# Edge attributes projected and turned beside the sort of a four-layer graph kernel

## The chip, the cores and the metric

The kernel runs on one core of a Trainium2 chip. The metric is the device time of one execution in microseconds (us); the median of three executions stands for the kernel. The profile is of one further execution.

## The reference

Four graph layers over 100,000 nodes with 64 features and 50,000 edges that are sorted by destination. Only the second and the third use edge attributes:

```python
# second layer (GATv2), edge_attr: 50000 x 16
e = (edge_attr @ W_e).reshape(-1, HEADS, C)
g = leaky_relu(xl[src] + xr[dst] + e, 0.2)
...
# third layer, edge_attr: 50000 x 18; s = source, t = destination
qe = q[s] * scale + (edge_attr @ q_rpe_w + q_rpe_b).reshape(e, H, D)
ke = k[t] + (edge_attr @ k_rpe_w + k_rpe_b).reshape(e, H, D)
ve = v[t] + (edge_attr @ v_rpe_w + v_rpe_b).reshape(e, H, VD)
compat = einsum('ehd,ehd->eh', qe, ke)
```

The first layer is a graph attention with a tanh, the fourth a relational convolution with a gated unit. All is in float32.

## The kernel before

Edges are worked in 98 chunks of 512 (`CE`), four tiles of 128. The program is a row of stages, each a block in which every engine has its own instruction list, written out by hand; engines meet by semaphores alone. `slots` runs a body over all chunks with lags: `k2` in a body is the chunk two behind the newest, so one body holds work of several chunks, in the order in which the code has it. `hold` is a wait with a no-op behind it. All ordinary loads and stores go through SyncE's queue (SP), in the order of its list; gathers and scatters by index go through GpSimd (POOL).

**Setup and sort** (`prep_lists`, with `tables_start` beside it). The edges' source keys are sorted by a bitonic network of 136 levels. In a level DVE compares and selects keys (L453 to L455), ACT copies the payload (L368), and DVE selects the payload after that copy (L459, L460). 18 times the layout changes, and PE transposes keys and payload (L489). Beside it, in every second level, DVE makes half of a piece of the node table (L1222), SP loads and stores that table (L1233, L1236), and POOL gathers source rows in 376 instructions (L1248). The block ends when all engines have ended.

**First stage** (`conv_gat`): the first layer.

**Second stage** (`conv_gatv2`). DVE's list is a chain of sweeps and elementwise operations; its first sweep in a chunk is L1580. The 16 attributes of an edge are loaded as rows (L1099), turned by PE (L1111) into the bank of the norm's variance, copied by ACT (L1116) and used by a matmul (L1645).

**Third stage** (`conv_edges`): the destination half of the third layer. SP loads, for each chunk, `eo1` rows, the flags `keep`, two saved feature tiles and the attribute rows, and stores `x2e` and `vc_rows`. POOL gathers rows of `eo1` by the position of the edge's source. PE turns the rows (`p_oT`, L1878), DVE sweeps them (L1803) and forms `z` (L1815), ACT applies Gelu, DVE adds (L1799); PE centres (L800), takes the variance (L808) and projects, two matmuls to a tile:

```python
pe.matmul(p_qkv[k.u][:, at], hT[k.u][:, at], c.w_qkv[:], start=True, stop=False)
ins = pe.matmul(p_qkv[k.u][:, at], ea.T[k.u][0:ATTR + 1, at], c.w_rpe[:], start=False, stop=True)
```

(L1843, L1844). The 18 attributes with a column of ones are turned by PE (L1111) and copied by DVE (L1827). ACT evicts the projection in two parts (L1767, L1768); DVE multiplies q and k and adds up.

Stages four to seven (source half of the third layer, two parts of the fourth, the last pass over nodes) have no part in the change.

Of the kernel before, what the change touches and what calls it, by code (L numbers as in the profile page):

```python
# [31 lines left out]
P = 128  # L32
D = 64
# [11 lines left out]
SIGMOID_SET = 2  # L45
GELU_SET = 10
# [266 lines left out]
def prep_lists(nc, c, s, src, dst, weight, etype, dram, beside):  # L313
# [4 lines left out]
    beside_act, beside_sync, beside_pool, row_piece = beside  # L318
    with Scope(nc, "sort") as r:
# [17 lines left out]
        with nc.Block() as block:  # L337
# [145 lines left out]
            def _(pe):  # L483
# [13 lines left out]
                for m, (k, j) in enumerate(levels):  # L497
                    need = "T" if j < 7 else "A"
                    if need != layout:
# [4 lines left out]
                        layout = need  # L504
                for _ in range(2):
# [5 lines left out]
def setup_tiles(c):  # L511
# [13 lines left out]
    c.w_rpe = sc.sb("w_rpe", [19, P])  # L525
# [15 lines left out]
def setup(nc, c, w, lists):  # L541
# [4 lines left out]
    with Scope(nc, "setup") as s:  # L546
# [11 lines left out]
        with nc.Block() as block:  # L558
# [38 lines left out]
            def _(sp):  # L597
# [28 lines left out]
                ld(c.w_rpe[1:19, 0:32], w["L2_gnn_q_rpe_w"])  # L626
                ld(c.w_rpe[1:19, 32:64], w["L2_gnn_k_rpe_w"])
                ld(c.w_rpe[1:19, 64:128], w["L2_gnn_v_rpe_w"])
# [16 lines left out]
            def _(dve):  # L645
# [20 lines left out]
                step(dve.tensor_tensor(c.w_rpe[0:1, :], brow[:, 0, :], brow[:, 1, :], ALU.add))  # L666
# [410 lines left out]
class EdgeAttr:  # L1077


    def __init__(self, s, table, width, ones, p=None, both=False):  # L1080
        self.table, self.w, self.ones = table, width, ones
        self.rows = [s.sb(f"ea{u}", [P, TPC, 32]) for u in range(2)]
        self.T = [s.sb(f"eaT{u}", [32, CE]) for u in range(2 if both else 1)]
        self.p = p or s.ps("p_ea", (32, CE))
        self.loaded = [s.sem(f"ea_loaded{u}") for u in range(2)]
        self.turned, self.ready, self.cleared = s.sem("ea_turned"), s.sem("ea_ready"), s.sem("ea_cleared")

    def clear(self, eng):
        for u in range(2):
            eng.memset(self.rows[u][:], 1.0).then_inc(self.cleared, 1)  # L1090

    def load(self, sp, c, k):
        if k.first:
            sp.wait_ge(self.cleared, 2)
        else:
            hold(sp, self.turned, k.n - 2)
        at = slice(self.ones, self.ones + self.w)
        if not k.last:
            sp.dma_start(self.rows[k.u][:, :, at], edge_rows(self.table, k)).then_inc(self.loaded[k.u], 16)  # L1099
            return  # L1100

        base = (c.NCH - 1) * CE
# [1549 lines left out]
```

## Time and profile before

| | us |
|---|---|
| median of 3 runs (6151.63 to 6160.91) | 6151.65 |
| profiled execution, its own time | 6170.26 |
| its span | 6168.4 |
| PE busy | 4119.7 (67%) |
| DVE busy | 4687.1 (76%) |
| ACT busy | 3269.8 (53%) |
| POOL busy | 4298.7 (70%) |

The span runs from the first to the last instruction of one execution. Busy time is a mean over stages with different limits, so the rows below are taken stage by stage. PE is TensorE, PEld its weight loads, DVE VectorE, ACT ScalarE, POOL GpSimd, SP SyncE. Names are those of the program, without buffer numbers, and L12 is line 12 of the kernel; the first three stages share the prefix `l_`. "Granted clock" is TensorE's, 1.00 for 2.4 GHz and 0.50 for 1.2 GHz.

### The profile page before, as it was taken

Reading aid. Unit: us, or ns where it says so; the run is one execution under the profiler, and the core shown is the slowest. Engines: PE = TensorE matmul, PEld = TensorE weight load, DVE = VectorE, ACT = ScalarE, POOL = GpSimd, SP = SyncE. Lnnn points to the kernel's source line nnn. Section 1 sums busy time; section 2 is a strip of 40 time slices with the busy share of each in tenths; the row PEclk is TensorE's granted clock in tenths of the full one; section 3 lists DMA queues with packets and bytes.
Section 4 is the critical chain, followed back from the end, with each engine's and each line's share of the span. In section 5 each row is a group of like instructions: output and inputs, shape, how many; then the busy total and the mean of one; then the engine's idle time right before and its main releaser. Section 6 shows DMA issues by size and latency. Waiting matters only on the chain. (4 is left out here: it accounts for less than half of the span.)

```text
span 6168.4 us, 85901 instructions
## 1 busy us (share of the span) xinstructions
PE 4119.7 (67%) x15111; PEld 2141.9 (35%) x15111; DVE 4687.1 (76%) x9072; ACT 3269.8 (53%) x5658; POOL 4298.7 (70%) x4877
## 2 busy tenths in 40 slices
PE   0102666555699997999977877775999677777500
PEld 0001222222244444666643333333444344444300
DVE  6887999999699997666656666666998676666577
ACT  1112555555477776778877777775666233333200
POOL 6777777777666664555547777776886677777743
PEclk9999999955799998999988888887999788888755
DMA  3442333333466666999944444443433333333387
GB/s 110 138 147 79 88 86 86 86 86 83 112 173 171 173 173 132 185 186 183 187 120 125 121 123 126 125 120 76 95 95 87 61 71 70 70 68 70 75 335 313
DMA packets 949963, 773.07 MB, mean 125 GB/s; under 512 B 661199, under 2 KB 727708, under 8 KB 945875
## 3 DMA queue, kind: packets, MB, share of 16 engines
q1 hardware_dynamic: 817197, 613.52, 34.2%
q0 software_dynamic: 125504, 131.83, 13.7%
q10 hardware_dynamic: 7174, 26.80, 1.1%
q14 instruction: 64, 0.52, 0.0%
q8 instruction: 24, 0.39, 0.0%
HBM read 472.43 MB, written 310.28 MB: 127 GB/s over the span
## 5 line engine op out<-in xcount | busy, mean ns | idle before, releaser
L224 ACT ACT_TABLE_LOAD x511 | 655.6, 1283 | 78.9 <-PEq L337 27.1
L1008 POOL DMA_INDIRECT l_rows<-x,l_num x392 | 446.4, 1139 | 148.4 <-issue 93.3
L1008 POOL DMA_INDIRECT l_rows<-eo,l_num x392 | 385.9, 985 | 148.2 <-issue 96.4
L1044 POOL DMA_INDIRECT m<-l2s_out,l2s_snum x392 | 390.6, 996 | 140.3 <-issue 99.3
L1008 POOL DMA_INDIRECT l3a_rows<-m,l3a_num x392 | 412.0, 1051 | 106.3 <-issue 89.6
L1044 POOL DMA_INDIRECT xg<-l3b_out,l3b_snum x392 | 395.8, 1010 | 113.3 <-issue 89.2
L1044 POOL DMA_INDIRECT x<-l_out,l_snum x392 | 391.9, 1000 | 107.0 <-issue 92.0
L1248 POOL DMA_INDIRECT pre_src_rows<-in_x,all_idx_src x376 | 378.8, 1008 | 123.4 <-issue 123.4
L1008 POOL DMA_INDIRECT l_rows<-in_x,l_num x392 | 387.9, 990 | 106.6 <-issue 92.6
L1008 POOL DMA_INDIRECT l3b_rows<-g_rows,l3b_num x392 | 387.3, 988 | 106.2 <-issue 92.0
L1008 POOL DMA_INDIRECT l2s_rows<-vc_rows,l2s_num x392 | 386.8, 987 | 106.3 <-issue 98.8
L927 DVE TENSOR_TENSOR_SCAN l2s_sums<-l2s_p_carried,l2s_sums,l2s_ex 128x512 f32<-128x512 f32 x97 | 124.4, 1283 | 287.8 <-ACT l2s_p_carried L918 287.8
L2509 PE MATMUL l3b_p_gate<-all_w_gate,l3b_acc 128*128 128x256 f32 x784 | 303.0, 554 | 36.3 <-DVEq L2467 35.1
L1441 PE MATMUL l_p_hT<-all_ident,l_h 128*128 128x128 f32 x392 | 109.3, 434 | 295.8 <-DVE l_h L755 295.8
L368 ACT ACTIVATE prep_pay<-prep_pay 128x512 f32<-128x512 f32 x136 | 85.7, 630 | 394.4 <-DVEq L452 394.4
L489 PE MATMUL prep_ptk<-all_ident,prep_key 128*128 128x128 f32 x72 | 20.1, 434 | 402.8 <-DVEq L438 402.8
L2501 PE MATMUL l3b_p<-all_ident,l3b_hm 128*128 128x128 f32 x392 | 122.1, 337 | 235.7 <-DVEq L2460 235.7
L1803 DVE TENSOR_TENSOR_SCAN l_p_oT<-l_keep,l_end_T,l_p_oT 64x512 f32<-64x512 f32 x98 | 127.5, 1301 | 198.7 <-PE l_p_oT L1878 152.7
L2560 POOL TENSOR_TENSOR dl_min<-dl_min,all_shift 128x1600 f32<-128x1600 f32 x32 | 125.2, 3912 | 185.4 <-DMA dl_min<-m 185.4
L2509 PEld LDWEIGHTS l3b_p_gate<-all_w_gate,l3b_acc 128*128 128x128 f32 x784 | 216.3, 290 | 105.8 <-issue 63.0
L1444 PE MATMUL l_p_score<-l_hT,all_w_att 128*128 128x512 f32 x196 | 200.5, 1126 | 76.2 <-ACT l_hT L1348 76.2
L2428 ACT ACTIVATE l3b_h<-l3b_p 128x512 f32<-128x512 f32 x98 | 58.5, 597 | 344.7 <-PE l3b_p L2502 344.7
(419 smaller groups left out, 13692.8 us busy)
## 6 DMA issues: line engine op xcount, KB each, us to landing
l_far<-far_d SPq DMA_DIRECT2D x196, 256.0 KB, 3.6
xg<-l2s_bg_row SPq DMA_DIRECT2D x97, 512.0 KB
dl_xin<-xg SPq DMA_DIRECT2D x31, 1600.0 KB, 10.4
l2s_bg_x<-x SPq DMA_DIRECT2D x97, 260.0 KB, 2.9
x<-ts_row SPq DMA_DIRECT2D x31, 812.5 KB, 4.5
l_keep<-keep_d SPq DMA_DIRECT2D x196, 128.0 KB, 6.8
xs<-l_xT SPq DMA_DIRECT2D x98, 256.0 KB
hs<-l_hT SPq DMA_DIRECT2D x98, 256.0 KB, 3.2
```

Of the source, the lines that this page charges most:

```text
L224: act.add_instruction(mybir.InstLoadActFuncSet(name=nc.get_next_instruction_name(), ins=[], outs=[], act_func_set_id=which))
L368: act.activation(pay[(n + 1) % 2][:], pay[n % 2][:], ACT.Copy).then_inc(pay_copied, 1)
L927: dve.tensor_tensor_scan(self.sums[k.u][:], self.carried(), self.ex[:, 1, :], 0.0 if k.start else self.sums[1 - k.u][:, CE - 1:CE], ALU.mu ...
L1008: pool.indirect_dma_start(self.buf[k.q][:, j, at:at + w], None, table, bass.IndirectOffsetOnAxis(ap=self.num[k.q][:, m, j:j + 1], axis=0)) ...
L1044: pool.indirect_dma_start(self.table, bass.IndirectOffsetOnAxis(ap=self.num[k.q][:, j:j + 1], axis=0), self.out[k.q][:, j, 0:self.cols], N ...
L1248: pool.indirect_dma_start(c.src_rows[:, t, :], None, x, bass.IndirectOffsetOnAxis(ap=c.idx_src[:, t:t + 1], axis=0)).then_inc(c.src_gather ...
L1441: ins = pe.transpose(p_hT[:, j * P:(j + 1) * P], h[:, j, :], c.ident[:])
L1444: pe.matmul(p_score[:], c.w_att0[:], hT[:], start=True, stop=True).then_inc(m["scored"], 1)
L1803: swept = step(dve.tensor_tensor_scan(p_oT[D:P, ::-1], keep[k1.q][D:P, ::-1], p_oT[D:P, ::-1], end_T[D:P, bass.ds(k1.i, 1)], ALU.mult, ALU ...
L2501: pe.transpose(p_01[:, cols], hm[:, j, 0:P], c.ident[:])
L2509: ins = pe.matmul(p_gates[:, j, :], acc[k1.u][:, j * P:(j + 1) * P], c.w_gate[:], start=True, stop=True)
L2560: pool.tensor_tensor(min_[k.u][:], min_[k.u][:], over_rows(c.shift3[0:NP, :], NR), ALU.add).then_inc(pool_done, 1)
```

## The change

The attributes leave the second and the third stage. A new class `Attrs` works beside the sort: in three of every four levels it takes one chunk, loads its 16 and 18 attributes side by side into rows of 64 (a column of ones ahead of the 18), turns the rows on PE, copies the turn on ACT, projects the 18 with `w_rpe` on PE, evicts the projection on ACT, and stores the turned 16 (`eaT`) and the projection (`rpe`) in device memory. The biases, q's, k's and v's among them, are in that projection. SP's list beside the sort is written anew so that attribute transfers and those of the node table alternate; POOL clears the row buffers first.

The second stage loads `eaT` as it is. In the third, PE's second matmul and its turn go, DVE adds the stored projection to `p_qkv` in one operation and writes q, k, v and the products into one tile `out`; ACT's two evictions and DVE's copy of the turn go. `p_oT` gets a second PSUM buffer.

```diff
@@ prep_lists: ACT, in each level n
                     act.activation(pay[(n + 1) % 2][:], pay[n % 2][:], ACT.Copy).then_inc(pay_copied, 1)
+                    i = Attrs.at_level(n)
+                    if i is not None:
+                        attrs.evict(act, i - 1)
+                        attrs.copy_out(act, i)
@@ prep_lists: PE, in each level m, behind a change of layout
+                    i = Attrs.at_level(m)
+                    if i is not None:
+                        attrs.project(pe, c, i - 1)
+                        attrs.turn(pe, c, i)
@@ tables_start: SP
+        for i in range(2):
+            fetch(i)
+        for i in range(3):
+            attrs.load(sp, c, i)
+        for n in range(2 * pieces + 8):
+            i = Attrs.at_level(n)
+            if i is not None:
+                attrs.load(sp, c, i + 3)
+                attrs.store(sp, i - 2)
+            elif n < 2 * pieces:
+                keep(n // 4)
+                fetch(n // 4 + 2)
+        attrs.done(sp)
@@ tables_start: POOL, ahead of its gathers
+        attrs.clear(pool)
@@ new class Attrs
+    def at_level(n):
+        return None if n % 4 == 3 else n // 4 * 3 + n % 4
+    def clear(self, pool):
+        for q in range(4):
+            pool.memset(self.rows[q][:], 0.0).then_inc(self.cleared, 1)
+        pool.wait_ge(self.cleared, 4)
+        for q in range(4):
+            pool.memset(self.rows[q][:, :, AT18:AT18 + 1], 1.0).then_inc(self.cleared, 1)
+    def load(self, sp, c, i):
...
+        for table, at, w in ((self.ea16, 0, 16), (self.ea18, AT18 + 1, 18)):
+            sp.dma_start(self.rows[q][:, 0:tiles, at:at + w],
+                         table[i * CE:i * CE + tiles * P, :].rearrange("(j p) f -> p j f", p=P)).then_inc(self.loaded[q], 16)
+    def store(self, sp, i):
...
+        sp.wait_ge(self.copied, i + 1)
+        sp.dma_start(self.eaT[i * 16:(i + 1) * 16, :], self.T[q][0:16, :]).then_inc(self.T_saved[q], 16)
+        sp.wait_ge(self.evicted, i + 1)
+        sp.dma_start(self.rpe[i * P:(i + 1) * P, :], self.out[q][:]).then_inc(self.out_saved[q], 16)
+    def turn(self, pe, c, i):
...
+        for j in range(TPC):
+            ins = pe.transpose(self.p_T[u][:, j * P:(j + 1) * P], self.rows[q][:, j, :], c.ident[:])
+        ins.then_inc(self.turned, 1)
+    def project(self, pe, c, i):
...
+        pe.wait_ge(self.copied, i + 1)
+        for j in range(TPC):
+            at = slice(j * P, (j + 1) * P)
+            ins = pe.matmul(self.p_out[u][:, at], self.T[q][AT18:AT18 + 19, at], c.w_rpe[AT18:AT18 + 19, :], start=True, stop=True)
+        ins.then_inc(self.projected, 1)
+    def copy_out(self, act, i):
...
+        act.wait_ge(self.turned, i + 1)
+        act.activation(self.T[q][:], self.p_T[u][:], ACT.Copy).then_inc(self.copied, 1)
+    def evict(self, act, i):
...
+        act.wait_ge(self.projected, i + 1)
+        act.activation(self.out[q][:], self.p_out[u][:], ACT.Copy).then_inc(self.evicted, 1)
@@ conv_gatv2
                     if k1:
-                        ea.load(sp, c, k1)
+                        if not k1.round:
+                            hold(sp, m["g_summed"], k1.n - 4)
+                        sp.dma_start(ea[k1.q][:], eaT[bass.ds(k1.i * 16, 16), :]).then_inc(ea_loaded[k1.q], 16)
...
-                    if k2:
-                        ea.copy_out(act, k2.n)
...
-                        hold(pe, ea.ready, k3.n)
+                        hold(pe, ea_loaded[k3.q], 16 * (k3.r + 1))
...
-                        hold(pe, norm.logged, k2.n)
-                        ea.turn(pe, c, k2)
@@ conv_edges: SP
-                    if k1:
-                        ea.load(sp, c, k1)
+                    if k2:
+                        if not k2.round:
+                            hold(sp, m["qkv_out"], k2.n - 4)
+                        sp.dma_start(edge[k2.q][:].rearrange("p j f -> p (j f)"), feature_rows(rpe, k2)).then_inc(edge_loaded[k2.q], 16)
@@ conv_edges: ACT
-                        act.activation(qk[k5.u][:], v[:, :, 0:D], ACT.Copy)
-                        act.activation(vc[k5.q][:, :, 0:D], v[:, :, D:P], ACT.Copy).then_inc(m["qkv_out"], 1)
@@ conv_edges: DVE, behind the reduction of chunk k5 and ahead of the rows of chunk k3
+                    if k4:
+                        if not k4.round:
+                            dve.wait_ge(vc_saved[k4.q], 16 * k4.r)
+                        dve.wait_ge(edge_loaded[k4.q], 16 * (k4.r + 1))
+                        dve.wait_ge(m["qkv_done"], k4.n)
+                        dve.tensor_tensor(out[k4.q][:, :, 0:2 * D], p_qkv[k4.u][:].rearrange("p (j f) -> p j f", j=TPC), edge[k4.q][:], ALU.add
+                                          ).then_inc(m["qkv_out"], 1)
...
-                        dve.wait_ge(ea.turned, k3.n)
-                        dve.tensor_copy(ea.T[k3.u][:], ea.p[:]).then_inc(ea.ready, 1)
@@ conv_edges: PE
-                        pe.matmul(p_qkv[k.u][:, at], hT[k.u][:, at], c.w_qkv[:], start=True, stop=False)
-                        ins = pe.matmul(p_qkv[k.u][:, at], ea.T[k.u][0:ATTR + 1, at], c.w_rpe[:], start=False, stop=True)
+                        ins = pe.matmul(p_qkv[k.u][:, at], hT[k.u][:, at], c.w_qkv[:], start=True, stop=True)
...
-                        ea.turn(pe, c, k2)
...
-                        if k1:
-                            hold(pe, m["z_ready"], k1.n)
+                        if not k0.first:
+                            hold(pe, m["z_ready"], k0.n - 2)
...
-                            ins = pe.transpose(p_oT[:, j * P:(j + 1) * P], rows.buf[k0.q][:, j, :], c.ident[:])
+                            ins = pe.transpose(p_oT[k0.u][:, j * P:(j + 1) * P], rows.buf[k0.q][:, j, :], c.ident[:])
```

## Rows read from the trace of the kernel before

**Rows 1.** Windows: sort, second and third stage; busy us, granted clock, DMA share, GB/s.

```profile
74.00:530.00 456.00, 35.44 (x144) 28.23 (x144) 383.76 (x810) 85.22 (x136) 343.75 (x340) 1.00 0.43 135
1620.00:2380.00 760.00, 698.29 (x2873) 334.35 (x2872) 737.98 (x1342) 549.43 (x1061) 446.29 (x467) 1.00 0.65 170
2430.00:3110.00 680.00, 641.92 (x3002) 426.98 (x2999) 463.31 (x748) 540.31 (x749) 384.35 (x465) 0.93 0.96 184
```

**Rows 2.** Source lines: ns min/median/max, first and last start, of the two sweeps.

```profile
L1580 DVE TENSOR_TENSOR_SCAN l_xT<-l_keep,l_end_T,l_p_xT x98: 1281/1283/1287, 1605.3 to 2360.1; 64x512 f32<-64x512 f32 x98
L1803 DVE TENSOR_TENSOR_SCAN l_p_oT<-l_keep,l_end_T,l_p_oT x98: 1300/1301/1304, 2416.4 to 3117.7; 64x512 f32<-64x512 f32 x98
```

**Rows 3.** Timeline of PE, third stage, full clock: start, us, line, operation.

```profile
2785.02 1.02 PE L800 MATMUL l_n_p_cen<-l_x,all_w_center 128*128 128x512 f32 x2
...
2786.19 0.48 PE L1844 MATMUL l_p_qkv<-all_w_rpe,l_eaT 19*128 19x128 f32 x2
2786.61 0.49 PE L1843 MATMUL l_p_qkv<-all_w_qkv,l_hT 128*128 128x128 f32 x2
...
2790.45 0.60 PE L1111 MATMUL l_p_ea<-all_ident,l_ea 128*32 128x128 f32 x4
2790.89 0.60 PE L1878 MATMUL l_p_oT<-all_ident,l_rows 128*128 128x128 f32 x4
2791.33 1.02 PE L800 MATMUL l_n_p_cen<-l_x,all_w_center 128*128 128x512 f32 x2
```

**Rows 4.** DMA queues, third stage (2430:3110): packets, MB, share of 16 engines.

```profile
q1 hardware_dynamic: 227905, 112.97, 64.5%
q0 software_dynamic: 12013, 12.31, 31.2%
```

**Rows 5.** Lines, third stage: busy, mean ns, idle before and its releasers.

```profile
L1803 DVE TENSOR_TENSOR_SCAN l_p_oT<-l_keep,l_end_T,l_p_oT 64x512 f32<-64x512 f32 x94 | 122.3, 1301 | 187.7 <-PE l_p_oT L1878 141.7 <-DMA l_keep<-keep_d 46.0
L1815 DVE SCALAR_TENSOR_TENSOR l_z<-l_p_oT,all_scale1T,l_h 128x512 f32<-128x512 f32 x94 | 70.5, 750 | 3.2 <-DVE l_p_oT L1803 0.2
L1827 DVE COPY l_eaT<-l_p_ea 32x512 f32<-32x512 f32 x94 | 62.9, 669 | 0.0
```

**Rows 6.** Timeline of PE, third stage, half clock.

```profile
2768.03 0.79 PE L1844 MATMUL l_p_qkv<-all_w_rpe,l_eaT 19*128 19x128 f32 x2
2768.76 0.80 PE L1843 MATMUL l_p_qkv<-all_w_qkv,l_hT 128*128 128x128 f32 x2
```

**Rows 7.** DMA queue of SP, sort (74:530).

```profile
q1 hardware_dynamic: 9268, 50.23, 31.4%
```

**Rows 8.** Timeline of the sort: levels with and without a table piece, and a turn.

```profile
286.25 0.63 ACT L368 ACTIVATE prep_pay<-prep_pay 128x512 f32<-128x512 f32 x1 [1.54 <-DVEq L452]
286.30 0.43 DVE L453 TENSOR_TENSOR sort_swap<-prep_key 128x256 int32<-128x256 f32 x1
...
289.34 0.42 DVE L453 TENSOR_TENSOR sort_swap<-prep_key 128x256 int32<-128x256 f32 x1
...
291.50 0.43 DVE L453 TENSOR_TENSOR sort_swap<-prep_key 128x256 int32<-128x256 f32 x1
...
297.80 1.11 PE L489 MATMUL prep_ptk<-all_ident,prep_key 128*128 128x128 f32 x4 [20.56 <-DVEq L438]
```

**Rows 9.** Timeline of the sort's end.

```profile
546.77 0.94 POOL L1248 DMA_INDIRECT pre_src_rows<-in_x,all_idx_src  x1 [0.30 <-issue]
...
552.04 0.61 POOL L1265 COPY l_fill_m<-all_zero_rows 128x512 f32<-128x512 f32 x1 [4.33 <-POOLq L337]
552.05 0.42 DVE L740 TENSOR_REDUCE l_n_mean<-pre_src_rows 128x4 f32<-128x256 f32 x1 [8.49 <-PEq L337]
```

**Rows 10.** Windows as in rows 1: first and fourth stage.

```profile
1400.00:1500.00 100.00, 58.69 (x114) 21.17 (x114) 92.47 (x190) 54.90 (x127) 79.10 (x97) 0.50 0.30 83
3180.00:4190.00 1010.00, 789.40 (x2864) 388.75 (x2862) 646.86 (x1151) 758.93 (x1057) 779.52 (x932) 0.83 0.43 122
```

**Rows 11.** DMA gather queue, second stage (1620:2380).

```profile
q0 software_dynamic: 12027, 12.53, 10.4%
```

More of the change, by code:

```diff
@@ L317, in prep_lists @@
     N = c.N
[L318 removed]
+    beside_act, beside_sync, beside_pool, row_piece, attrs = beside
     with Scope(nc, "sort") as r:
@@ L1074, in gather_scatter @@
         sct.done(pool, c.NCH)
[L1077 to L1102, printed above, removed]
-        tiles, rest = (c.E - base) // P, (c.E - base) % P
-        sp.dma_start(self.rows[k.u][:, 0:tiles, at],
-                     self.table[base:base + tiles * P, :].rearrange("(j p) f -> p j f", p=P)).then_inc(self.loaded[k.u], 16)
-        sp.dma_start(self.rows[k.u][0:rest, tiles, at], self.table[base + tiles * P:c.E, :]).then_inc(self.loaded[k.u], 16)
-    def turn(self, pe, c, k):
-        hold(pe, self.loaded[k.u], 16 * (k.t + 1) + (16 if k.last else 0))
-        for j in range(TPC):
-            ins = pe.transpose(self.p[0:32, j * P:(j + 1) * P], self.rows[k.u][:, j, :], c.ident[:])
-        ins.then_inc(self.turned, 1)
-    def copy_out(self, act, n):
-        act.wait_ge(self.turned, n)
-        act.activation(self.T[0][:], self.p[0:32, :], ACT.Copy).then_inc(self.ready, 1)
 class Stats:
@@ L1455, in feature_rows, with conv_gatv2 @@
     return table[bass.ds(k.i * P, P), :]
-def conv_gatv2(nc, c, dram, x1, e1, eo1, edge_attr, xs, hs):
+def conv_gatv2(nc, c, dram, x1, e1, eo1, eaT, xs, hs):
     with Scope(nc, "l1") as s:
@@ L1469, in conv_gatv2 @@
         hT = [s.sb(f"hT{q}", [P, CE]) for q in range(4)]
-        ea = EdgeAttr(s, edge_attr, 16, 0, norm.p_var)
+        ea = [s.sb(f"ea{q}", [16, CE]) for q in range(4)]
+        ea_loaded = [s.sem(f"ea_loaded{q}") for q in range(4)]
         g = s.sb("g", [P, CE])
@@ L1697, in conv_edges @@
         norm = NormT(s, "n", bufs=2)
-        ea = EdgeAttr(s, edge_attr, ATTR, 1, both=True)
+        edge = [s.sb(f"edge{q}", [P, TPC, P]) for q in range(4)]
         keep = [s.sb(f"keep{q}", [P, CE]) for q in range(4)]
-        qk = [s.sb(f"qk{u}", [P, TPC, D]) for u in range(2)]
         prod = s.sb("prod", [P, TPC, 4, 8])
-        vc = [s.sb(f"vc{q}", [P, TPC, VC]) for q in range(4)]
+        out = [s.sb(f"out{q}", [P, TPC, D + VC]) for q in range(4)]
         end_o, end_T = s.sb("end_o", [P, P]), s.sb("end_T", [P, P])
         wide = s.sb("wide", [P, 2, 2, D])
-        p_oT, p_back = s.ps("p_oT"), s.ps("p_back")
+        p_oT, p_back = [s.ps(f"p_oT{u}") for u in range(2)], s.ps("p_back")
         p_qkv = [s.ps(f"p_qkv{u}") for u in range(2)]
-        own_loaded, x1_loaded, h1_loaded, keep_loaded, vc_saved = (
-            [s.sem(f"{n}{q}") for q in range(4)] for n in ("own_loaded", "x1_loaded", "h1_loaded", "keep_loaded", "vc_saved"))
+        own_loaded, x1_loaded, h1_loaded, keep_loaded, edge_loaded, vc_saved = (
+            [s.sem(f"{n}{q}") for q in range(4)] for n in ("own_loaded", "x1_loaded", "h1_loaded", "keep_loaded", "edge_loaded", "vc_saved"))
         x2_saved = [s.sem(f"x2_saved{u}") for u in range(2)]
@@ L1802, in body @@
                         dve.wait_ge(rows.rows_free, k1.n)
-                        swept = step(dve.tensor_tensor_scan(p_oT[D:P, ::-1], keep[k1.q][D:P, ::-1], p_oT[D:P, ::-1],
+                        swept = step(dve.tensor_tensor_scan(p_oT[k1.u][D:P, ::-1], keep[k1.q][D:P, ::-1], p_oT[k1.u][D:P, ::-1],
                                                             end_T[D:P, bass.ds(k1.i, 1)], ALU.mult, ALU.add))
                     if k5:
+                        o = out[k5.q]
                         if not k5.start:
@@ L2606, in gnn @@
     x2e, vc_rows = table("x2e", (edges, 2 * D)), table("vc_rows", (edges, VC))
+    eaT, rpe = table("eaT", (c.NCH * 16, CE)), table("rpe", (c.NCH * P, CE))
     with Scope(nc, "all") as sc:
```

140 lines of the change are left out of this document (90 added, 50 removed).

## The prediction, made before the change was run

> **What bounds the kernel now.** I read the windows by stage first. Each line gives, after the length, the busy time of PE, PE's weight loads, DVE, ACT and POOL, then the granted clock and the DMA share. Three stages are touched [rows 1]. In the sort, DVE is busy for 384 of 456 us, while PE has 35 and ACT 85. In the second stage (`conv_gatv2`) DVE is busy for 738 of 760 us, 97%. In the third stage (`conv_edges`) no compute engine but PE is near full: PE has 642 of 680, DVE 463, ACT 540; but the sixteen DMA engines are at 0.96. The remaining stages see nothing of the change.
>
> The pace of the two edge stages is that of their sweeps, one for each of 98 chunks [rows 2]: (2360.1 - 1605.3)/97 = 7.78 us in the second, (3117.7 - 2416.4)/97 = 7.23 us in the third.
>
> The third stage then needs a closer look, as two limits lie on top of each other. In an undisturbed chunk at full clock PE runs without a gap from one centring matmul to the next, 2785.02 to 2791.33: 6.31 us [rows 3]. That is the compute pace, and PE sets it. Yet the mean is 7.23. The DMA queues say why [rows 4]: of 16 x 680 us of engine time, SP's queue (q1) has 64.5% and the gather queue (q0) 31.2%. With 680/7.23 = 94 chunks that is 74.6 and 36.1, together 110.7 engine-us for each chunk, or 6.92 us of all sixteen engines. DVE's sweep waits for 46.0 us on `keep`, a load, beside 141.7 us on PE [rows 5], and PE's own chunk of 6.31 us leaves the rest of the mean, 0.92 us, to loads that land late and to PE at half clock after such stalls [rows 6]. So I read the stage as DMA-bound over a long stretch, with PE the bound for a few chunks at a time.
>
> **The change, part by part.**
>
> *Second stage.* Four transposes on PE, one copy on ACT and one load of 512 small pieces for each chunk go; a load of 16 rows comes. DVE loses no instruction, and has 22 us of idle time in all. The gain is between 0 and 22 us; nothing that leaves is waited for by DVE in a steady chunk, so I take 0.
>
> *Third stage, engines.* PE loses the second matmul of each of four tiles; with its neighbour, the step from one to the next is 2786.61 - 2786.19 = 0.42 us, so 1.68 us, and the attribute turn, 2790.89 - 2790.45 = 0.44 us [rows 3]. PE's chunk falls from 6.31 to 4.2 us. ACT loses two evictions out of 540/94 = 5.75 us. DVE loses the 0.67 us copy of `eaT` and gets an add of 128x512 from PSUM and SBUF, for which the nearest row is the 0.75 us operation of the same operands [rows 5]: 463/94 = 4.93 becomes 5.0 us. The new waits of DVE (for `edge_loaded`, `vc_saved`) stand ahead of the x2 rows, the scaling and the next x2; an edge load is issued two chunks ahead of its add, so I give this wait no price of its own while the queue keeps up. The two PSUM buffers for `p_oT` let the turns run ahead of DVE. The compute pace would thus be at most 5.75 us. If compute alone set the stage, this would be worth 98 x (7.23 - 5.75) = 145 us. That is the lower end of this term.
>
> *Third stage, DMA.* The load of 512 pieces of 72 B is replaced by 128 pieces of 2 KB: 36 KB becomes 256 KB for each chunk. The price of a piece: in the sort q1 moves 9268 packets of 5420 B on average in 31.4% of 16 x 456 us [rows 7], 247 ns each, 0.0456 ns for a byte. In the third stage the mean packet takes 0.645 x 16 x 680/227905 = 30.8 ns for 496 B; 22.6 ns of that are its bytes, which leaves 8.2 ns for the packet. Then 72 B are 11.5 ns and 2 KB are 101.6 ns (an estimate from these rows). Out go 512 x 11.5 ns = 5.9, in come 128 x 101.6 ns = 13.0: +7.1 engine-us, 0.44 us for each chunk if the engines stay as full as they are, 98 x 0.44 = +43 us. If a compute side that no longer limits fills the engines entirely, the chunk takes (110.7 + 7.1)/16 = 7.36 us, +13 us. I take +20, nearer to the second, because compute is then clearly the faster side.
>
> The Trainium skill, "DMA: Bandwidth & Descriptors", section Specifications, wants pieces of 512 B and more for the full rate; by that alone the new load would be a relief, the opposite sign. The rows price the small piece at about 12 ns, so here bytes outweigh pieces; the first rival carries the other case.
>
> *Sort.* For each of 98 chunks: two loads, four turns on PE, a copy on ACT, four matmuls on PE, an eviction on ACT, two stores; three chunks in every four sorting levels. In data the sort has room: 1024 pieces of 64 and 72 B and 144 of 2 KB are 1024 x 11.5 + 144 x 101.6 = 26.4 engine-us, 98 times over 16 x 456 us is +0.36 on a share of 0.43. SP issues four transfers more for each chunk; the node table's loads queue behind them, but are issued five levels before DVE wants them. ACT does 0.63 us of payload copy in each level [rows 8]; with two more operations of at most that, 1.9 us, it fits into even a level without a table piece, 291.50 - 289.34 = 2.16 us.
>
> What may not fit is the chain between PE and ACT. The copy of one chunk's turn (0.63 us) must end before PE projects it; the turn of the next follows on PE, and only then comes the next copy, behind which ACT's payload copy of the next level waits, and for that DVE. At what clock? In the sort four transposes take 1.11 us [rows 8], in the third stage at full clock the step was 0.44 us: PE runs at half clock here, although the sort's window, which has no clock record of its own, prints 1.00. At half clock the step between tiles is 2768.76 - 2768.03 = 0.73 us [rows 6], so four are 2.9 us. The chain is 0.63 + 2.9 + 1.11 = 4.6 us at half clock, and 0.63 + 1.68 + 0.6 = 2.9 at full. Three of them against four plain levels of DVE, 2 x 3.04 + 2 x 2.16 = 10.4 us [rows 8]: 13.9 against 10.4 at half clock, 8.7 at full. There are 32 such groups; the 18 changes of layout, counted in the code, make the levels they fall into longer, so I count only half of the groups as plain: 16 x 3.5 = 56 us at half clock, none at full.
>
> Some of it is hidden: POOL's last gather starts at 546.77, and DVE idles 8.5 us before the next stage [rows 9]. POOL itself gets eight clears ahead of its 376 gathers; the nearest row is a copy of twice the largest one's size at 0.61 us [rows 9], so between 0 and 4.9 us, on the path at the sort's end; I take 2. The sort's term is then between +2 and 56 - 8 = +48 us.
>
> Which clock? A stretch of the first stage with PE 59% busy stands at half clock (1.2 GHz); the fourth stage, with PE at 78%, has a mean of 0.83, so two thirds of it at 2.4 GHz [rows 10]. The chain would keep PE (2.9 + 1.1)/4.6 = 87% busy at half clock, but 2.3/3.5 = 66% at full clock. Between these rows I take 0.4 of the time at half clock: 0.4 x 56 - 8 = 14, with POOL's part +15 us.
>
> *Sum.* 0 + 20 + 15 = +35 us. The profiled execution took 6170.26 us, the median of the runs is 6151.65, 18.6 lower; I add to the median: 6187 us. This assumes nothing about what the longer execution held.
>
> **The rivals.** *The gathers get cheap (faster).* The same four gathers cost 0.104 x 16 x 7.78 = 12.9 engine-us for each chunk in the second stage and 36.1 in the third [rows 4, 11]. If they are slow only because they interleave with small pieces, taking 512 of these away could bring them half way back, 24.5: (110.7 + 7.1 - 11.6)/16 = 6.64 us, 98 x -0.59 = -58 us; with the sort's +15, 6109 us. It decides from q0 below about 26.5 engine-us for each chunk, where the new bytes and the sort are paid. For it: the factor of 2.8 between the stages. Against it: the second stage has small pieces too (64 B), and its gathers are cheap. The Trainium skill's rule on piece size ("DMA: Bandwidth & Descriptors", Specifications) speaks for this rival.
>
> *The sort stays at half clock and the engines no fuller (slower still).* +48 + 2 + 43 = +93: 6245 us. For it: the stretch at 59% is in the stage right after the sort. Against it: the chain at 87%.
>
> *Hidden on both sides (no change).* Full clock in the sort and the engines filled: +2 + 13, less a few us at the starts of the two stages, where POOL's clears leave: about 6160 us.
>
> **How the numbers follow.** Within 0.2% (12 us) a change of this kernel can hardly be told from none. Forecast (+15 to +70): 0.42. Slower still: 0.15. No change: 0.15. Faster: 0.28. So faster 0.28, same 0.15, slower 0.57. The range is 6080 to 6245: below lie the stronger forms of the first rival, down to the 145 us, above the worst of the second, together 0.2. The forecast's own range is 6165 to 6220.
>
> **What would show it.** In the changed profile the sort should last longer by about 15 us, with DVE idle ahead of its payload selections on ACT's copy, and ACT waiting on PE's projection; transposes at 0.27 us each there mean full clock, and no cost. In the second stage the sweeps keep 7.78 us. In the third, PE's share falls to about 60%, the DMA share stays at 0.95 or above, and the sweeps come every 7.3 to 7.6 us; waits move from PE to loads. A third stage below 7.0 us with q0 below 26 engine-us for each chunk makes me wrong, as does a DMA share that falls well below 0.9.

## The result and the profile after

| | before, us | changed, us | ratio, 95% interval |
|---|---|---|---|
| median (6 runs each) | 6151.64 (6141.76 to 6160.91) | 6178.91 (6170.34 to 6185.39) | 1.0045 [1.0035, 1.0056] |
| the same two kernels in a later job | 6147.94 (9 runs) | 6184.21 (5 runs) | 1.0055 [1.0042, 1.0069] |
| span of the first profile | 6168.4 | 6176.0 | |
| span of the second profile | 6153.2 | 6186.7 | |

The change costs 27 us in the first job. The first pair of profiles shows only 7.6 us, because the profiled execution of before was a long one, 18.6 us above the median of its runs: at the last sweep of the third stage the changed kernel is 18.5 us behind, and 10.9 of these it gets back in the stages that the change does not touch. The second pair, taken in the later job, shows 33.5 us. Both pairs are read below.

The windows of the three stages touched, as in [rows 1], moved by the shift of each stage:

```profile
74.00:530.00 456.00, 330.96 (x1316) 254.22 (x1316) 378.89 (x800) 190.24 (x330) 343.55 (x338) 1.00 0.79 212
1626.00:2386.00 760.00, 656.60 (x2484) 301.19 (x2484) 737.17 (x1340) 502.36 (x963) 381.01 (x467) 0.99 0.61 170
2438.00:3128.00 690.00, 453.09 (x1862) 282.89 (x1862) 467.31 (x744) 484.77 (x561) 370.12 (x462) 0.89 1.01 212
```

PE lost 189 us of work in the third stage (641.92 to 453.09), and the stage still became longer: the DMA share went from 0.96 to 1.01. In the sort PE went from 35 to 331 us, and DMA from 0.43 to 0.79. The sweeps, as in [rows 2]:

```profile
L1664 DVE TENSOR_TENSOR_SCAN l_xT<-l_keep,l_end_T,l_p_xT x98: 1281/1283/1287, 1611.1 to 2367.3; 64x512 f32<-64x512 f32 x98
L1874 DVE TENSOR_TENSOR_SCAN l_p_oT<-l_keep,l_end_T,l_p_oT x98: 1300/1301/1302, 2424.5 to 3136.2; 64x512 f32<-64x512 f32 x98
```

The second stage begins 5.8 us later and ends 7.2 later: (2367.3 - 1611.1)/97 = 7.796 us for each chunk, 7.781 before. The third begins 8.1 later and ends 18.5 later: 7.337 us against 7.230. So 10.4 us came up in the third stage itself. Its queues, as in [rows 4]:

```profile
q1 hardware_dynamic: 193037, 133.98, 69.8%
q0 software_dynamic: 11968, 12.26, 31.0%
```

With 16 x 7.337 us for each chunk that is 81.9 engine-us (microseconds of one of the sixteen DMA engines) on SP's queue and 36.4 on the gathers', 118.3 together (74.6, 36.1 and 110.7 before).

What the new add of the stored projection (L1895) waits for in the third stage: total us, times, longest.

```profile
DVE l_out L1895 <- PE l_p_qkv L1919: 104.2, 74, 3.0
DVE l_out L1895 <- DMA vc_rows<-l_out: 49.0, 18, 5.4
```

It waits for the last projection, and for the store that must leave `out` before the tile is written again; no wait of it ends on the load of the stored projection. The sweeps' wait for `keep` fell from 46.0 us to 4.5.

The sort. First the timeline of one chunk's chain (start, us), then all of its transposes (ns min/median/max) in the first and in the second profile of the changed kernel, then DVE's wait on the chain over the whole sort (total us, times, longest), then the end of the block, as in [rows 9]:

```profile
291.96 0.59 ACT L1325 ACTIVATE ts_at_T<-ts_at_p_T 64x512 f32<-64x512 f32 x1 [0.42 <-PE ts_at_p_T L1302]
292.69 2.04 PE L1314 MATMUL ts_at_p_out<-all_w_rpe,ts_at_T 19*128 19x128 f32 x8 [0.85 <-ACT ts_at_T L1325]
293.17 0.43 DVE L464 COPY_PREDICATED prep_pay<-sort_swap,prep_pay 128x256 f32<-128x256 int32 x1 [0.39 <-ACT prep_pay L369]
294.66 1.06 PE L1302 MATMUL ts_at_p_T<-all_ident,ts_at_rows 128*64 128x128 f32 x4
295.84 0.59 ACT L1325 ACTIVATE ts_at_T<-ts_at_p_T 64x512 f32<-64x512 f32 x1 [0.42 <-PE ts_at_p_T L1302]
```

```profile
L1302 PE MATMUL ts_at_p_T<-all_ident,ts_at_rows x392: 421/421/422, 70.3 to 519.4; 128*64 128x128 f32 x196
L1302 PE MATMUL ts_at_p_T<-all_ident,ts_at_rows x392: 272/421/421, 70.3 to 519.4; 128*64 128x128 f32 x196
```

```profile
DVE prep_pay L464 <- ACT prep_pay L369: 8.2, 14, 1.2
```

```profile
551.13 0.57 DVE L400 CAST all_perm<-prep_ptk 128x392 int32<-128x392 f32 x1 [1.26 <-PE prep_ptk L494]
...
552.41 0.94 POOL L1234 DMA_INDIRECT pre_src_rows<-in_x,all_idx_src  x1 [0.30 <-issue]
...
557.70 0.42 DVE L749 TENSOR_REDUCE l_n_mean<-pre_src_rows 128x4 f32<-128x256 f32 x1 [6.01 <-PEq L338]
```

The chain goes round in 295.84 - 291.96 = 3.88 us. DVE ends at 551.70; before, it ended 8.49 us ahead of 552.05, at 543.56. So it lost 8.1 us, and its waits on ACT's payload copy are 8.2. But POOL's gathers still end last (552.41 + 0.94, after 546.77 + 0.94), and the block moved by POOL's 5.64 us alone.

The second pair of profiles shows the same places in other sizes: POOL's last gather 4.3 us later, the second stage's sweeps 3.9 later at the start and 6.5 at the end, those of the third 10.4 and 33.0. There the third stage has 22.6 us of the 33.5.

### The profile page after: what moved, and what is told of

Same layout as the page of the kernel before. It is cut to its first block and busy times, and to the rows that moved or that the text cites. A ratio compares the mean times of both kernels' runs of the same rounds, so it can differ in the third digit from the quotient of the medians.

```text
span 6176.0 us, 85001 instructions
## 1 busy us (share of the span) xinstructions
PE 4159.8 (67%) x14719; PEld 2180.9 (35%) x14719; DVE 4697.0 (76%) x9072; ACT 3268.5 (53%) x5556; POOL 4228.7 (68%) x4881
## 5 line engine op out<-in xcount | busy, mean ns | idle before, releaser
L1017 POOL DMA_INDIRECT l_rows<-x,l_num x392 | 381.2, 972 | 151.4 <-issue 95.0
L1017 POOL DMA_INDIRECT l_rows<-eo,l_num x392 | 373.8, 953 | 149.3 <-issue 95.7
L2580 PE MATMUL l3b_p_gate<-all_w_gate,l3b_acc 128*128 128x256 f32 x784 | 300.4, 550 | 35.6 <-DVEq L2538 34.5
L1314 PE MATMUL ts_at_p_out<-all_w_rpe,ts_at_T 19*128 19x128 f32 x784 | 200.7, 433 | 87.5 <-ACT ts_at_T L1325 87.5
L1528 PE MATMUL l_p_score<-l_hT,all_w_att 128*128 128x512 f32 x196 | 200.5, 1127 | 76.3 <-ACT l_hT L1432 76.3
L817 PE MATMUL l_n_p_var<-l_n_sq,all_w_mean 128*128 128x512 f32 x392 | 234.4, 681 | 24.7 <-ACT l_n_sq L813 24.6
L813 ACT ACTIVATE l_n_sq<-l_n_p_cen 128x512 f32<-128x512 f32 x196 | 117.0, 597 | 252.9 <-PE l_n_p_cen L809 252.9
```

What stands on the lines that cost most here:

```text
L813: act.activation(self.sq[:], self.of(self.p_cen, k)[:], ACT.Square).then_inc(self.squared, 1)
L817: pe.matmul(self.p_var[:], c.w_mean[:], self.sq[:], start=True, stop=True).then_inc(self.spread, 1)
L1017: pool.indirect_dma_start(self.buf[k.q][:, j, at:at + w], None, table, bass.IndirectOffsetOnAxis(ap=self.num[k.q][:, m, j:j + 1], axis=0)) ...
L1314: ins = pe.matmul(self.p_out[u][:, at], self.T[q][AT18:AT18 + 19, at], c.w_rpe[AT18:AT18 + 19, :], start=True, stop=True)
L1528: pe.matmul(p_score[:], c.w_att0[:], hT[:], start=True, stop=True).then_inc(m["scored"], 1)
L2580: ins = pe.matmul(p_gates[:, j, :], acc[k1.u][:, j * P:(j + 1) * P], c.w_gate[:], start=True, stop=True)
```

## The experiments

Ten new kernels, and the pair once more (c_before, c_after), ran in four further jobs. The kernel before took 6186.62, 6147.94, 6181.15 and 6188.13 us in them (medians), so ratios are compared, and paces within a job where there are two. One table holds the readings of the third stage: the pace from the first to the last sweep, and the engine time for each chunk of both queues, which is their share x 16 x pace.

| kernel | pace, us | q1 | q0 | sum | ratio to before |
|---|---|---|---|---|---|
| before, first profile | 7.230 | 74.6 | 36.1 | 110.7 | |
| before, second (c_before) | 7.124 | 75.7 | 35.8 | 111.5 | one run |
| changed, first | 7.337 | 81.9 | 36.4 | 118.3 | 1.0045 [1.0035, 1.0056] |
| changed, second (c_after) | 7.357 | 81.1 | 35.5 | 116.6 | 1.0055 [1.0042, 1.0069] |
| e1: sort part alone | 7.509 | 76.3 | 39.5 | 115.8 | 1.0000 [0.9988, 1.0011] |
| e5: third stage alone | 7.719 | 82.7 | 40.1 | 122.9 | 1.0024 [1.0012, 1.0035] |
| e11: before, longer tables, one row | 7.653 | 77.1 | 40.5 | 117.7 | 1.0001 [0.9986, 1.0016] |
| e4: before, 128 rows | 6.284 | 74.8 | 12.4 | 87.2 | 0.9817 [0.9801, 0.9833] |
| e3: changed, 128 rows | 6.720 | 85.0 | 11.1 | 96.1 | 0.9881 [0.9862, 0.9901] |
| e6: changed, late add | 7.291 | 81.0 | 35.6 | 116.5 | 1.0050 [1.0037, 1.0064] |
| e7: changed, 128 rows, late add | 5.468 | 88.5 | 7.7 | 96.2 | 0.9751 [0.9738, 0.9764] |
| e9: e6 with an eighth of the edge load | 7.254 | 69.5 | 44.8 | 114.3 | 0.9991 [0.9980, 1.0003] |
| e10: e6 with 512 small pieces more | 7.776 | 87.6 | 36.2 | 123.8 | 1.0068 [1.0044, 1.0092] |

**The two parts, each alone.** In e1 the attributes are worked beside the sort, and the stages of before read them again. In e5 the third stage is the new one, the sort and the second stage are old; no projection is stored, and the stage reads the saved features `hs`, of the same shape, in its place.

```diff
 e1: conv_gatv2 and conv_edges as before, with a copy of w_rpe at partition 0
-        conv_edges(nc, c, dram, eo1, xs, hs, rpe, x2e, vc_rows)
+        conv_edges(nc, c, dram, eo1, xs, hs, a["edge_attr_18"], x2e, vc_rows)
 e5: tables_start, prep_lists and conv_gatv2 as before
-        conv_edges(nc, c, dram, eo1, xs, hs, a["edge_attr_18"], x2e, vc_rows)
+        conv_edges(nc, c, dram, eo1, xs, hs, hs, x2e, vc_rows)
```

> The attributes are turned, projected and stored beside the sort as in the changed kernel, but the second and third stages are those of the kernel before and read the attribute rows again (the stored tables are not read). Theory (POOL's gathers end the sort's block, and DVE's longer sort hides behind them): the block ends 5 to 7 us later, as in the changed kernel, where POOL's last gather moved from 546.77 to 552.41; sweeps of the second and third stage keep 7.78 and 7.23 us; in all +6 us, ratio 1.001. Rival (the sort carries most of the measured +27 us, through something that the one profile does not show): +15 to +25 us, ratio 1.0025 to 1.004.

> The sort and the second stage are those of the kernel before; the third stage is that of the changed kernel, but reads the saved feature tiles hs (same shape and bytes) in the place of the stored projection, so its result is not the reference's. Theory (DMA engines full): sweeps 7.34 us apart against 7.23, the DMA share at 1.0, q0 and q1 together 118 engine-us for each chunk, in all +11 to +13 us, ratio 1.002. Rival (the third stage costs nothing, the loss is in the sort and behind it): ratio 1.000. Second rival (the third stage loses more in runs that no profile shows): +20 to +25 us, ratio 1.004.

The sort alone cannot be told from no change (-7 to +7 us), although its profile has POOL's last gather at 557.0. The third stage alone costs 0.24%, 15 us [7, 22]. Its pace was not the 7.34 us that I expected, but the kernels that kept the old gathers ran at 7.5 to 7.7 us in that job: q0 stood at 39 to 40 engine-us, and the sum of 122.9 makes 7.68 us of full engines. So the theory holds in its place (the third stage, engines full) and missed the level. What can be compared is e1, whose third stage is the old one, in the same job: 7.509 us against 7.719, 0.21 us or 21 us over the stage. The two parts do not add up to the whole: 0 and 15 us are 12 short of the 27, about as much as the three intervals leave open, and no run shows where these 12 would be.

**Why the gathers cost 36 engine-us.** Of the 50,000 sources 30,370 are no destination and have no position; all of these index one row of zeros behind `eo1`, 311 of 512 in a chunk. In e4 and e3 they are spread over 128 equal rows, by the partition that writes the node's entry. The same is done for `g_rows`, the table of the fourth layer that is read by the same positions. In e11 these rows lie in memory as well, but everybody still points at the first.

```diff
-            pool.memset(s.row[u][:, :, 0:POS].bitcast(I32), c.NCH * CE).then_inc(s.no_pos, 1)
+            pool.iota(s.row[u][:, :, 0:POS].bitcast(I32), pattern=[[0, NR], [0, 1]], base=c.NCH * CE, channel_multiplier=1).then_inc(s.no_pos, 1)
 e11 has only the lines below
-                sp.dma_start(eo1[c.NCH * CE:c.NCH * CE + 1, :], c.zero_rows[0:1, :])
+                sp.dma_start(eo1[c.NCH * CE:c.NCH * CE + P, :], c.zero_rows[:])
 g_rows likewise, with c.quiet[0]; both tables have edges + P rows
```

> The kernel before, where a source without a position no longer points at one row behind eo1 (and behind g_rows) but at one of 128 equal rows, by the partition that wrote the node's entry; nothing else changes. Theory (the gathers of the third stage cost 36 engine-us for each chunk against 13 in the second because most of their indices meet in one row): gather packets fall from 556 to 150 to 200 ns, q0 from 36.1 to 10 to 13 engine-us for each chunk, the sum from 110.7 to about 87, 5.4 us, and PE sets the pace: 6.31 us; 98 x (7.23 - 6.31) = -90 us, ratio 0.985. Rival (the gathers are slow because they interleave with small pieces, or because the engines are full): packets stay at 450 ns or more, ratio 1.000.

> The kernel before with the two tables longer by 127 rows and 128 equal rows stored behind them, as in e4_spread_before, while every source without a position still points at the first of them. Theory (many indices in one row make the gathers slow): gather packets stay at 550 to 630 ns, the third stage's pace at 7.1 to 7.6 us, ratio 1.000. Rival (the longer tables lie differently in memory, and that was the gain): packets near 180 ns, pace 6.28 us, ratio 0.982.

> The changed kernel with the same 128 rows. Theory (the change is held by the DMA engines alone): q0 falls to 10 to 13 engine-us for each chunk, the sum from 118 to about 95, 5.9 us, and the pace to 5.9 to 6.1 us, as PE has only 4.2 to 4.8 us of work and ACT 5.2; 98 x (6.0 - 7.34) = -131 us on the changed kernel, about -105 on the kernel before, ratio 0.983: better than the same edit in the kernel before, where PE stops at 6.31 us. Rival (another limit, the new waits of DVE or the chain between the engines, lies close below 7.3 us): the pace stays above 6.8 us, ratio above 0.996.

The window, the queues and the sweeps of e4, third stage:

```profile
2430.00:3010.00 580.00, 579.73 (x2937) 398.22 (x2938) 451.73 (x734) 528.40 (x735) 384.55 (x462) 1.00 0.87 214
```

```profile
q1 hardware_dynamic: 226317, 111.95, 74.4%
q0 software_dynamic: 11913, 12.22, 12.3%
```

The same bytes on q0 (12.2 MB) take 12.4 engine-us in the place of 36.1. PE is busy for 579.73 of 580 us at full clock, and the pace, 6.284 us, is the 6.31 us that [rows 3] gave for PE's chunk. The kernel before becomes 1.8% faster, somewhat more than the expected 0.985; against e1 in the same job, with the same old stage, the pace fell by 1.225 us. The gain is all in the third stage: behind its last sweep e4 takes 3041.4 us and e1 3041.8. e11, at 7.653 us and 1.0001, shows that the length and place of the tables have no part in it. And with 128 rows the waits for loads and stores are gone: in the third stage of e4, e3 and e7 no wait ends on a transfer of SP's queue, where the kernel before has 46.0 us on `keep` alone.

e3 went against its theory: the changed kernel with 128 rows has less PE work than e4 and is slower, 6.72 us, with the DMA share down to 0.89. Its timeline shows why; one round at full clock, and one in which PE falls to half clock for a while (the variance takes 1.84 us in the place of 1.10):

```profile
2700.75 0.68 DVE L1870 TENSOR_TENSOR l_x<-l_z,l_x 128x512 f32<-128x512 f32 x1
...
2701.68 1.10 PE L809 MATMUL l_n_p_cen<-l_x,all_w_center 128*128 128x512 f32 x2 [0.23 <-DVE l_x L1870]
...
2703.56 1.10 PE L817 MATMUL l_n_p_var<-l_n_sq,all_w_mean 128*128 128x512 f32 x2 [0.33 <-ACT l_n_sq L813]
...
2704.49 0.61 PE L1919 MATMUL l_p_qkv<-all_w_qkv,l_hT 128*128 128x128 f32 x4
...
2705.24 0.69 DVE L1895 TENSOR_TENSOR l_out<-l_p_qkv,l_edge 128x512 f32<-128x512 f32 x1 [1.05 <-PE l_p_qkv L1919]
...
2707.05 0.68 DVE L1870 TENSOR_TENSOR l_x<-l_z,l_x 128x512 f32<-128x512 f32 x1
...
2713.38 0.68 DVE L1870 TENSOR_TENSOR l_x<-l_z,l_x 128x512 f32<-128x512 f32 x1
...
2716.68 1.84 PE L817 MATMUL l_n_p_var<-l_n_sq,all_w_mean 128*128 128x512 f32 x2
...
2719.11 0.69 DVE L1895 TENSOR_TENSOR l_out<-l_p_qkv,l_edge 128x512 f32<-128x512 f32 x1 [2.06 <-PE l_p_qkv L1919]
...
2720.91 0.68 DVE L1870 TENSOR_TENSOR l_x<-l_z,l_x 128x512 f32<-128x512 f32 x1
```

It is a ring. DVE's add (L1895) waits for the last projection; that stands in PE's list behind the variance, which waits for ACT's squares, and these for the centring of the x2 (L1870) that DVE made 4.5 us earlier; the next x2 stands in DVE's list behind the add. One round takes 2707.05 - 2700.75 = 6.30 us at full clock and 2720.91 - 2713.38 = 7.53 in the other. No engine is full: in the 625 us of e3's window PE has 441, DVE 463, ACT 480.

**The late add.** e6 and e7 move the add behind the scaling of the next chunk, the last place in DVE's body. Then rows and scaling no longer wait for it.

```diff
-                    if k4:
...
-                        dve.wait_ge(m["qkv_done"], k4.n)
-                        dve.tensor_tensor(out[k4.q][:, :, 0:2 * D], p_qkv[k4.u][:].rearrange("p (j f) -> p j f", j=TPC), edge[k4.q][:], ALU.add
-                                          ).then_inc(m["qkv_out"], 1)
                     if k3:
...
                         norm.scale_to(dve, k3, hT[k3.u][:])
+                    if k4:
...
+                        dve.wait_ge(m["qkv_done"], k4.n)
+                        dve.tensor_tensor(out[k4.q][:, :, 0:2 * D], p_qkv[k4.u][:].rearrange("p (j f) -> p j f", j=TPC), edge[k4.q][:], ALU.add
+                                          ).then_inc(m["qkv_out"], 1)
```

> The changed kernel, with DVE's add of the stored projection moved behind the scaling of the chunk after it, so that the next x2 and with it PE's centring no longer wait, through that add, for the last projection. Theory (in the changed kernel the DMA engines are full and the ring of waits from the add over x2, centring, variance and projection back to the add is not the limit): the pace stays that of the changed kernel within 0.1 us, ratio to it 0.998 to 1.000, so 1.0025 to 1.0045 on the kernel before. Rival (the ring costs pace in the changed kernel too, with PE at half clock after each stall): 0.3 us less for each chunk, ratio 1.000 or below.

> The changed kernel with the 128 rows of the run e3_spread_after and the late add. Theory (with the gathers cheap, the ring of waits from DVE's add back to itself set 6.3 us at full clock and 6.7 us on average): without the ring DVE has 5.3 us of work, the DMA engines 95.7/16 = 6.0 us; the pace falls to 6.0 to 6.2 us, 50 to 70 us under e3_spread_after, ratio 0.977 to 0.980, a little better than the kernel before with 128 rows (0.9817). Rival (it is PE's clock, not the ring: a PE that waits runs at half clock, and its 7 to 8 us of work at half clock set the pace): the pace stays at 6.6 us or more, ratio 0.987 to 0.990.

> The changed kernel once more, with a second profile, in the same job as the other kernels here. Theory: ratio 1.0045 again, between 1.003 and 1.006, the sum of the sort alone (1.000) and the third stage alone (1.0024) with their intervals; the third stage's pace 7.3 to 7.8 us with a DMA share of 1.0. Rival (the parts add to each other): ratio above 1.006.

> The kernel before once more, for a second profile. Theory (the third stage is DMA-bound, and the cost of its gathers differs from run to run): everything but the third stage and the fourth repeats within 3 us, and the third stage's pace lies between 7.2 and 7.6 us, in step with q0. Rival (the first profile stood for all runs): the third stage's pace is 7.23 us again.

```profile
2436.00:2960.00 524.00, 378.17 (x1908) 250.59 (x1909) 481.17 (x765) 492.69 (x575) 404.81 (x465) 1.00 1.10 284
```

```profile
L1874 DVE TENSOR_TENSOR_SCAN l_p_oT<-l_keep,l_end_T,l_p_oT x98: 1300/1301/1302, 2423.6 to 2954.0; 64x512 f32<-64x512 f32 x98
```

This is the window of the third stage and the sweeps of e7. The pace is 5.468 us, below what I expected: DVE has 481 of 524 us and ACT 493, PE is granted the full clock at 72% busy, and the DMA share reads 1.10. The kernel takes 5991.65 us (6147.94 before in that job): it beats the kernel before by 2.5% and the changed one by 3.1%. So with 128 rows and the late add the edit that was slower by itself ends below e4, which goes without it (0.9751 against 0.9817). The pace is also below the 95.7/16 = 6.0 us that I had taken for the least that sixteen engines allow. In e6, where the one row stayed, the late add moves the pace by 0.07 us and the time from 1.0055 to 1.0050, within the intervals: the ring is not the limit while the gathers are. The waits of e6 moved instead of ending, from the add to PE's turns of the rows, which wait for a load:

```profile
PE l_p_oT L1949 <- DMA l_rows<-eo: 137.4, 75, 3.6
```

(23.8 us in the changed kernel.) The runs c_before and c_after repeat the pair: c_after lies within its range, while the pace of c_before, 7.124 us, is 0.1 us under the first profile's and just under the 7.2 to 7.6 that I expected.

**The edge load's bytes and the small pieces.** e9 loads 16 of the 128 rows of the stored projection, e10 adds 512 pieces of 72 B that nobody reads, both on e6.

```diff
 e9
-                        sp.dma_start(edge[k2.q][:].rearrange("p j f -> p (j f)"), feature_rows(rpe, k2)).then_inc(edge_loaded[k2.q], 16)
+                        sp.dma_start(edge[k2.q][0:16].rearrange("p j f -> p (j f)"), feature_rows(rpe, k2)[0:16, :]).then_inc(edge_loaded[k2.q], 16)
 e10, behind the edge load
+                        sp.dma_start(small[k2.q][:], edge_rows(e1, k2)[:, :, 0:18]).then_inc(small_loaded[k2.q], 16)
```

> The changed kernel with the late add (as e6_add_late, 7.29 us a chunk, q0 and q1 together 116.5 engine-us), where the third stage loads 16 of the 128 rows of the stored projection for each chunk and leaves zeros in the rest, so its result is not the reference's. Theory (bytes are what the new load costs: 128 x 101.6 ns = 13.0 engine-us): the sum falls by 11.4 to 105, the pace to about 6.6 us, -70 us, ratio 0.993 to 0.995. Rival (the load's bytes find room beside the gathers that wait, and something else sets the pace): pace 7.1 us or more, ratio above 1.002.

> The changed kernel with the late add, and in the third stage one more load for each chunk, of 512 pieces of 72 B that nobody reads: the pieces that the change took away, without their turn and their matmuls. Theory (a piece costs 11.5 ns, 5.9 engine-us for each chunk, and the engines are full): the sum rises to 122, the pace to 7.65 us, +35 us, ratio 1.009 to 1.012. Rival (small pieces slow the gathers down, the case of the first rival of the prediction): q0 rises by 5 engine-us or more, the pace to 7.9 us or more, ratio 1.014 or more. Second rival (they find room): pace 7.3 us, ratio 1.005.

The queues of e9 and of e10, third stage:

```profile
q1 hardware_dynamic: 175743, 108.52, 59.9%
q0 software_dynamic: 11631, 11.94, 38.6%
```

```profile
q1 hardware_dynamic: 230773, 131.10, 70.4%
q0 software_dynamic: 11615, 11.91, 29.1%
```

e9 took 11.5 engine-us off q1 against e6, as priced, but q0 rose by 9.2 with the same bytes. The time is 0.6% under e6's (another job), about 36 us, half of what the theory said; the pace, 7.254 us, is not the 6.6 of the theory but within what the rival gave (7.1 or more). Still, with an eighth of the new load the changed kernel costs nothing measurable (0.9980 to 1.0003, against 1.0037 to 1.0064 for e6): that load carries the loss. e10 added 6.6 to q1, as priced (5.9), and the sum rose by 7.3; its ratio, 1.0068, lies below the expected 1.009 to 1.012, with an interval that reaches from no cost to the lower end. e8 (below), whose third stage is the changed one without the late add, ran in the same job at 7.733 us (sweeps from 2549.3 to 3299.4), with 40.2 engine-us on q0; measured against that, e9 gains 0.48 us and e10 loses 0.04. So the gathers' packet time is not a fixed cost: it stretches where q1 leaves room (44.8) and shrinks where q1 needs it (36.2). No run here gives the law of it.

**The chain beside the sort.** e8 runs the four projection matmuls twice.

```diff
-        for j in range(TPC):
+        for j in [*range(TPC), *range(TPC)]:
             at = slice(j * P, (j + 1) * P)
             ins = pe.matmul(self.p_out[u][:, at], self.T[q][AT18:AT18 + 19, at], c.w_rpe[AT18:AT18 + 19, :], start=True, stop=True)
```

> The changed kernel, where the projection beside the sort runs its four matmuls twice into the same place. Theory (the chain of turn, copy, projection on PE and ACT runs at half clock, 3.88 us from one chunk's copy to the next where it is the limit, 2.04 of them the projection; it fits beside the sort now with little to spare): 5.92 us for each chunk, 98 x 5.92 = 580 us from 74 on, so the sort's block ends 95 to 110 us later, DVE idle ahead of its payload selections. Rival (a PE that is busier is granted the full clock, 3.4 us for each chunk): the block ends within 10 us of the changed kernel's, transposes at 0.27 us each.

```profile
302.71 0.59 ACT L1325 ACTIVATE ts_at_T<-ts_at_p_T 64x512 f32<-64x512 f32 x1 [0.42 <-PE ts_at_p_T L1302]
303.45 3.75 PE L1314 MATMUL ts_at_p_out<-all_w_rpe,ts_at_T 19*128 19x128 f32 x16 [0.85 <-ACT ts_at_T L1325]
...
307.13 1.06 PE L1302 MATMUL ts_at_p_T<-all_ident,ts_at_rows 128*64 128x128 f32 x4
...
308.31 0.59 ACT L1325 ACTIVATE ts_at_T<-ts_at_p_T 64x512 f32<-64x512 f32 x1 [0.42 <-PE ts_at_p_T L1302]
```

```profile
DVE prep_pay L464 <- ACT prep_pay L369: 118.4, 58, 3.5
```

The timeline of e8: the chain now goes round in 308.31 - 302.71 = 5.60 us, still at half clock (four transposes take 1.06 us, one takes 421 ns in the median of 392, and the granted clock from 530 to 630 us is 0.50). The sweeps of the second stage begin at 1737.2 in the place of 1611.1: 126 us later, more than the 95 to 110 expected. DVE waits 118.4 us for ACT's payload copy, 8.2 in the changed kernel. The one run took 6347.48 us. So the chain is the limit once it is longer than four levels of DVE allow (3 x 5.60 = 16.8 us against 10.4), and a PE that was busy for 387 of the sort's 456 us did not get the full clock there.

## Why the prediction came out as it did, step by step

**What bounds the third stage.** The reading as DMA-bound held: the share rose to 1.01 (1.00 in e5's and 0.99 in c_after's window), the 189 us that PE lost bought nothing, and e4 and e7 show what the stage does when the engines are relieved. What I had not seen is why they were full. The 36.1 engine-us of q0 were compared with 12.9 in the second stage, and the first rival put the factor down to small pieces that interleave. It was the one row. Nor is a share of 1.0 a wall by itself, since e7 held 1.10; that transfers set the pace here rests on e4, e6 and e9.

**Second stage: 0.** Measured +1.4 us (7.781 to 7.796) and +2.6 (to 7.808): nothing leaves the path there.

**Third stage, engines.** This step failed: "the compute pace would thus be at most 5.75 us", and before it "an edge load is issued two chunks ahead of its add, so I give this wait no price of its own". I considered the add's wait for its load, which ends none of its waits in the trace, and gave no price to those for the projection (104.2 us) and for the store of `vc_rows` (49.0 us). The wait for the projection closes the ring of e3, 6.30 us at full clock and up to 7.53 below it, no better than the 6.31 us of before. It cost nothing clear of the noise in the changed kernel (e6 against c_after), since the transfers set the pace, and so the sum came out unharmed, by luck; but the 145 us that I kept as the far end could not have come from this kernel. The late add of e7 brings the pace from 6.72 to 5.47, 98 x 1.25 = 122 us.

**Third stage, DMA: +7.1 engine-us, +20 us.** Measured: +7.6 in the first pair and +5.1 in the second, +10.4 us and +22.6 us. The third pair, e1 and e5, has +7.1 and +21 us. By the trace's packet records a 72 B piece took 13 ns in the mean (estimate 11.5) and a 2 KB piece 108 (101.6). Full engines, 117.8/16 = 7.36 us, is what both profiles of the changed kernel show (7.337, 7.357); the +20 itself was a choice between +13 and +43. The Trainium skill ("DMA: Bandwidth & Descriptors", Specifications) wants 512 B and more for the full rate, and by the byte the trace agrees: 72 B in 13 ns against 2048 in 108. The new load has seven times the bytes, and so the engine time rose. What e9 and e10 take from this step is its slope: against e8, in the same job, bytes taken away or added move the pace by less than a sixteenth of their engine time, as the gathers give way. Of the signs, the share (1.01) and the pace came as forecast; PE's share fell to 66% and not 60%, and the waits did not move to loads but to the projection and a store.

**Sort: +15 us** (its terms, 0.4 x 56 - 8 + 2, make 16). Measured +5.6 (+4.3 in the second pair; e1: 0, with an interval up to +7). The data term was exact: a share of 0.79, 0.43 + 0.36 forecast. Of the chain two sizes were wrong, against each other. The clock is half throughout, not 0.4 of the time: all 392 transposes of the first profile take 421 or 422 ns, and four together 1.06 us; in the second profile the fastest takes 272, the median 421. The chain is 3.88 us and not 4.6, as the projection takes 2.04 us and not 2.9: I had priced a tile by the step between two matmuls of two kinds. Three chains against four levels are 11.6 to 10.4 us; DVE lost 8.1 us, and the 8.5 us of slack behind POOL hid them. What is left is POOL's: its first gather moved from 45.67 to 47.47 (the clears, forecast 2), and its gathers take 504.9 us in the place of 501.1, which I had not priced. The sign that I gave for the clock, 0.27 us for a transpose, is right if one instruction is read (272 ns), and it did not come; four in a row divided by four give 0.27 us at half clock too, so it must not be read that way.

**The rivals.** The gathers did not get cheap: q0 36.1 to 36.4. The sort did stay at half clock, the condition of the slower rival, but cost 5.6 us where that rival had 50. Hidden on both sides did not come about: the engines were filled as it wanted, but the sort had no full clock, and the total is 27 us where it had less than 15. The parts of the first pair lie near its prices all the same (5.6 and 10.4 us against 2 and 13).

**Sum.** 0 + 20 + 15 = +35 forecast, +27 measured; 6178.91 us lies 8 us under the forecast. The place and the direction were reasoned; that the sum came so near is in part luck, as the sort's two wrong sizes worked against each other and the ring stayed hidden. The second pair has about 4 us in the sort, 3 in the second stage, 4 at the entry of the third, 23 in the third.

## What to carry to other kernels

When a gather queue is dear, look at its indices before its bytes: a default row that most indices share can set the pace of a stage, and a hundred copies of it cost one store. When an operation moves to another engine, draw the ring that its new waits close, with each engine's list order in it; a full resource beside it will hide that ring until somebody relieves it. And price a chain from the same operation in the same stage where you can, since its clock and its neighbours are part of the price.

## What the runs showed of the hardware

Gathers of 256 B rows took three times the engine time and more when 311 of 512 indices met in one row (36 to 45 engine-us for each chunk, 8 to 12 with 128 rows; 40.5 in e11 against 12.4 in e4). The mean DMA share of a profile is no hard ceiling at 1.0: e7 held 1.10 over 524 us, at 284 GB/s. And PE's clock does not follow its busy share alone: it stood at 1.00 with PE 72% busy in e7's third stage, at 0.91 with 71% in e3's, and beside the sort of the changed kernel, with PE 73% busy, the transposes took 421 ns, as in e8 at a granted clock of 0.50.
